# Turning the second head's exponentials on TensorE instead of by DMA in every fourth step of two attentions

## The edit

In every fourth step (u = 3, 7, ...) the DMA turns only the first head. The second head's two float16 halves are turned by eight TensorE transposes of 128x128 against a float16 identity, as a new job "t" two steps after the step's scores, into a projection bank read as 128 x 1,024 float16. VectorE copies the bank to PT. The weighing of that step waits for both, and so does the reuse of the buffers.

```diff
@@ def attention
-    TURNS = 2 if ipa else 1
+    TURNS = [2 if ipa else 1] * (PTS - 1) + [1]
...
+        for u in range(PTS - 1, U, PTS):
+            plan(s0 + u + 2, "t", b, u)
...
@@ block.sync
-                each = 2 // TURNS
-                for h in range(0, 2, each):
+                split = ("t", b, u) in JOB
+                each = 1 if split else 2 // TURNS[0]
+                for h in range(0, 1 if split else 2, each):
                     e = (2 * n + h) % PRING
                     wait(sp, pl_ready, 2 * n + h + each)
                     sp.dma_start_transpose(out=PT[n % PTS][:, h:h + each, :, :].rearrange("p h k n -> p (h k) n"),
...
@@ block.tensor
+            def turn_second(b, u):
+                n = b * U + u
+                wait(pe, pl_ready, 2 * n + 2)
+                o = bank(("t", b, u)).bitcast(F16)
+                for k in range(2 * QT):
+                    last = pe.transpose(o[:, k * P:(k + 1) * P],
+                                        PHL[:, (2 * n + 1) % PRING, k // QT, k % QT * P:(k % QT + 1) * P], identh[:, :])
+                last.then_inc(pj_filled.sem, 1)
+
...
@@ weigh
-                wait(pe, pt_loaded[n % PTS], 16 * TURNS * (n // PTS + 1))
+                wait(pe, pt_loaded[n % PTS], 16 * TURNS[n % PTS] * (n // PTS + 1))
+                if ("t", b, n % U) in JOB:
+                    wait(pe, pj_free, JOB["t", b, n % U] + 1)
...
@@ weights (ScalarE)
                 if n >= PTS:
-                    wait(a, pt_loaded[n % PTS], 16 * TURNS * (n // PTS))
+                    wait(a, pt_loaded[n % PTS], 16 * TURNS[n % PTS] * (n // PTS))
+                    old = ("t", (n - PTS) // U, (n - PTS) % U)
+                    if old in JOB:
+                        wait(a, pj_filled, JOB[old] + 1)
...
@@ low (VectorE)
+                if kind == "t":
+                    wait(v, pj_filled, JOB[u] + 1)
+                    v.tensor_copy(PT[k % PTS][:, 1, :, :].rearrange("p k n -> p (k n)"),
+                                  ps[:, bank_of(u), :].bitcast(F16)).then_inc(pj_free.sem, 1)
```

More of the change, by code:

```diff
@@ L135, in layernorm_stats, with attention @@
     return stat, rest, act
-def attention(nc, tag, X, ident, identb, stats, w, ctx_t, heads, ipa, scratch, x_in=None, routed=None):
+def attention(nc, tag, X, ident, identh, stats, w, ctx_t, heads, ipa, scratch, x_in=None, routed=None):
     HD = heads * DH
@@ L186, in attention @@
     JOB = {u: n for n, u in enumerate(jobs)}
-    HI = {u: n for n, u in enumerate([u for u in jobs if u[0] not in "iy"])}
+    HI = {u: n for n, u in enumerate([u for u in jobs if u[0] not in "iyt"])}
     NV = len(v_jobs) + len(first)
@@ L299, in attention @@
         ipa_v_loaded = ipa_sem("ipa_v_loaded")
-        pt_loaded = [sem(f"pt_loaded{k}", 16 * TURNS * G // PTS) for k in range(PTS)]
+        pt_loaded = [sem(f"pt_loaded{k}", 16 * TURNS[k] * G // PTS) for k in range(PTS)]
         xn_ready = sem("xn_ready", B)
@@ L586, in _ @@
             RUN = {"v": project_v, "x": turn_x, "q": project_q, "k": project_k, "o": turn_out, "y": project_y,
-                   "i": lambda b, k: turn_image(b)}
+                   "i": lambda b, k: turn_image(b), "t": turn_second}
             def scores(n):
@@ L1919, in network @@
         identb = sb("identb", [P, P], BF16)
+        identh = sb("identh", [P, P], F16)
         stats = {
@@ L1939, in _ @@
                 pool.tensor_copy(identb[:, :], ident[:, :])
+                pool.tensor_copy(identh[:, :], ident[:, :])
         tiles = "(t p) d -> p t d"
@@ L1953, in network @@
         ctx_t = chunks(a["ctxT"], P)
-        attention(nc, "A", X, ident, identb, stats, {
+        attention(nc, "A", X, ident, identh, stats, {
             "q": chunks(a["L0_xattn_Wq"], P), "k": chunks(a["wk0"], P), "v": chunks(a["wv0"], P),
@@ L1965, in network @@
         }, routed)
-        attention(nc, "C", X, ident, identb, stats, {
+        attention(nc, "C", X, ident, identh, stats, {
             "q": chunks(a["L1_xattn_Wq"], P), "k": chunks(a["wk1"], P), "v": chunks(a["wv1"], P),
```

## The program it belongs to

```python
# x: (4, 512, 256), ctx_768: (4, 512, 192), heads of 64; 16 heads in L0_xattn, 8 in L1_xattn
q, k, v = _split_heads(q_in), _split_heads(k_in), _split_heads(v_in)
s = jnp.einsum('bhid,bhjd->bhij', q, k) * SCALE
p = jax.nn.softmax(s, axis=-1)
o = jnp.einsum('bhij,bhjd->bhid', p, v)
...
x = x + _L0_xattn_ref(_layernorm(x, axis=-1), ctx_768, ...)      # "A" in the kernel
x = x + _L0_ffn_ref(_layernorm(x, axis=-1), ...)                 # "M"
x = x + _L1_xattn_ref(_layernorm(x, axis=-1), ctx_768, ...)      # "C"
x = x + _L1_ffn_ref(_layernorm(x, axis=-1), ...)                 # "F"
```

## Baseline

| | before |
|---|---|
| time of the profiled execution | 1105.96 us |
| its span in the profile | 1104.2 us |
| PE (TensorE matmul) busy | 914.9 us (83%) |
| PEld (TensorE weight load) busy | 698.9 us (63%) |
| DVE (VectorE) busy | 782.2 us (71%) |
| ACT (ScalarE) busy | 745.7 us (68%) |
| POOL (GpSimd) busy | 623.5 us (56%) |
| DMA queue of SyncE and others (q1), share of 16 engines | 66.6% |
| A_PT<-A_PHL, DMA transposes | 256, 3.4 us from issue to landing |
| C_PT<-C_PHL, DMA transposes | 64, 4.5 us from issue to landing |

### Profiler output for the unedited kernel

The page is one execution under the profiler, slowest core; times in us unless marked ns, Lnnn a source line. Parts: engine busy times, 40 slices in busy tenths (PEclk is TensorE's granted clock), DMA queues, the critical chain, the costliest instruction groups (busy, mean ns, idle before and its releaser), DMA issues. The chain is left out here.

```text
span 1104.2 us, 23943 instructions
## 1 busy us (share of the span) xinstructions
PE 914.9 (83%) x9014; PEld 698.9 (63%) x9014; DVE 782.2 (71%) x1550; ACT 745.7 (68%) x1254; POOL 623.5 (56%) x571
## 2 busy tenths in 40 slices
PE   5887998999999999997518999967888989960686
PEld 4655686767676777675417999955566767760344
DVE  5768778777877786676894444458978786639676
ACT  3387888698878887882533444445797878924686
POOL 2177766776686666772515555333686767813232
PEclk9899999999999999998758999988998999975899
DMA  9479999899989979994912222182899979943011
GB/s 265 164 127 193 160 157 152 153 171 151 163 145 184 158 149 152 149 175 65 321 67 73 77 75 75 58 282 43 173 187 173 168 145 172 173 78 114 6 35 39
DMA packets 433744, 153.57 MB, mean 139 GB/s; under 512 B 406592, under 2 KB 424192, under 8 KB 433600
## 3 DMA queue, kind: packets, MB, share of 16 engines
q1 hardware_dynamic: 429888, 141.82, 66.6%
q0 software_dynamic: 3744, 10.23, 2.9%
HBM read 38.62 MB, written 12.71 MB: 46 GB/s over the span
## 5 line engine op out<-in xcount | busy, mean ns | idle before, releaser
L477 POOL TENSOR_TENSOR A_PHL<-A_pr,A_PHL 128x508 f16<-128x508 f32 x256 | 295.2, 1159 | 134.5 <-ACT A_pr L754 133.6
L753 ACT ACTIVATE A_PHL<-A_ps,A_negmax 128x508 f16<-128x508 f32 x256 | 179.6, 701 | 17.9 <-DVE A_negmax L1003 15.3
L477 POOL TENSOR_TENSOR C_PHL<-C_pr,C_PHL 128x512 f16<-128x512 f32 x128 | 150.5, 1186 | 58.0 <-ACT C_pr L754 57.5
L754 ACT ACTIVATE A_pr<-A_ps,A_negmax 128x508 f32<-128x508 f32 x256 | 181.5, 709 | 0.0
L1003 DVE TENSOR_REDUCE A_negmax<-A_ps 128x2 f32<-128x1016 f32 x128 | 154.3, 1205 | 0.0
L598 PE MATMUL A_ps<-A_K,A_Q 64*128 64x512 f32 x768 | 124.1, 427 | 12.4 <-ACT A_pr L754 9.8
L616 PE MATMUL A_ps<-A_VH,A_PT 128*128 128x65 bf16 (+1 forms) x1024 | 109.5, 197 | 18.9 <-DMA A_PT<-A_PHL 18.6
L616 PEld LDWEIGHTS A_ps<-A_VH,A_PT 128*128 128x128 f16 (+1 forms) x1024 | 93.6, 98 | 47.7 <-DMA A_PT<-A_PHL 29.6
L617 PE MATMUL A_ps<-A_VL,A_PT 128*128 128x64 f16 (+1 forms) x1024 | 108.6, 194 | 0.0
L618 PE MATMUL A_ps<-A_VH,A_PT 128*128 128x65 bf16 (+1 forms) x1024 | 108.3, 195 | 0.0
L753 ACT ACTIVATE C_PHL<-C_ps,C_negmax 128x512 f16<-128x512 f32 x128 | 88.7, 693 | 15.1 <-DVE C_negmax L1003 14.5
(11 more groups left out here) (355 smaller groups left out, 2681.8 us busy)
## 6 DMA issues: line engine op xcount, KB each, us to landing
A_PT<-A_PHL SPq DMA_TRANSPOSE x256, 3.4
M_WINl<-in_L_ffn_w_in SPq DMA_DIRECT2D x4, 1024.0 KB, 11.9
M_WOUTl<-in_L_ffn_w_out SPq DMA_DIRECT2D x4, 1024.0 KB, 12.5
C_yc<-routed_rows SPq DMA_DIRECT2D x8, 512.0 KB, 5.2
ct_split<-A_CT SPq DMA_DIRECT2D x4, 768.0 KB, 4.1
C_CT<-ct_split SPq DMA_DIRECT2D x4, 768.0 KB, 8.0
M_rows<-M_xn SPq DMA_DIRECT2D x4, 512.0 KB, 9.0
out<-X SPq DMA_DIRECT2D x16, 128.0 KB, 1.7
```

Of the source, the lines that this page charges most:

```text
L477: pool.tensor_tensor(PHL[:, e % PRING, 1, 0:KEYS], pr[:, e % RING, 0:KEYS], PHL[:, e % PRING, 0, 0:KEYS], ALU.subtract).then_inc(pl_ready. ...
L753: a.activation(PHL[:, e % PRING, 0, 0:KEYS], o, ACT.Exp, bias=nm[:, n % 4, h:h + 1])
L754: a.activation(pr[:, e % RING, 0:KEYS], o, ACT.Exp, bias=nm[:, n % 4, h:h + 1]).then_inc(p_ready.sem, 1)
```

## A guess before measuring

The prediction took TensorE to bind most steps, the DMA only some. Plus 27 us of work, minus about 10 for DMA waits, minus about 5 for gaps, VectorE either way: about plus 12, so 1121 us, between 1106 and 1136.

## Measured

Run time went up by 0.80%.

The changed kernel took 1119.18 us (median of 7 runs, 1113.93 to 1122.23) against 1108.84 us of the kernel before (median of 7, 1104.75 to 1113.45): a ratio of 1.0080, 95% interval 1.0054 to 1.0106. The change costs 0.8%. The profiled execution after took 1117.42 us, with a span of 1115.7 us.

A forecast was written before the change was run, and what follows sets the result against it.

The forecast's parts named there:

- 27 us for new TensorE work: Eight added transposes, 0.5 to 0.7 us, 32 times in the first attention and 16 in the second: plus 27 us.
- 10 for shorter waits: Less DMA load shortens waits for transposes: minus about 10 us, 7 to 14 in the first attention, almost nothing in the second.
- 5 for filled gaps: The new job, between the Q and K projections, fills a few idle gaps: minus about 5 us.
- the engine that binds: In the first attention TensorE, busy for 95.5 of 100 us, binds most steps and the DMA only some.
- The rival of the forecast: DMA sets the pace of both attentions; an eighth less load gives 3% back: 1093 us; faster by over 0.5%: 0.18.
- priced at 1.2 us: VectorE's copy of 1,024 elements from PSUM, ahead of the next maxima, priced like them: 0.3 us a step.
- the light step between two projections: The new job sits between the Q and K projections, where it fills a few idle gaps: minus about 5 us.
- near 92% busy: VectorE in the second attention, busy for 83% before, gets 0.3 us a step more from the copy: near 92%.

## Afterwards

### Why the prediction was right in its time and wrong in its reasons

The forecast was 1121 us, slower; measured were 1119.18 us, 0.8% slower. The time came out near the forecast, but the sum behind it did not, so the nearness is luck. The sum was 27 us for new TensorE work, less 10 for shorter waits and 5 for filled gaps. What the runs show in its place is three stalls of 2.2 us each behind a shared PSUM bank, 1.5 us at a lower clock next to one of them, about 3 us of TensorE work that was paid for, and nothing measurable from the relief.

- **What bounds the kernel.** The prediction took TensorE, busy for 95 of 100 us in the first attention, as the engine that binds, so that 48 turns would cost 24 to 30 us. The work was sized right: eight transposes took 0.63 us, 30 us in all. That it would cost its length in most steps was the step that failed. A stretch of four steps with one turn took 15.54 us after 15.51 us before, with TensorE busy for 13.84 and 13.73 us. Only where TensorE never stood idle was the turn paid for: seven stretches grew by 3.0 us together, such as one from 13.39 to 13.88 us, which took 13.47 us with one transpose of eight. With three of the 48 turns handed back to the DMA the kernel took 1112.3 us against 1110.1 us before, a ratio of 1.0022 (0.9997 to 1.0046), although 28 us of new TensorE work were still in it. With TensorE's part cut to one transpose of eight and VectorE's copy to 64 columns the kernel took 1122.5 us, so nothing came back in total.
- **What the relief gives.** The prediction gave it about 10 us, from the waits for transposes. The waits did halve, but with the second head's turning left out and nothing in its place the kernel took 1108.3 us against 1107.5 us, a ratio of 1.0002 (0.9969 to 1.0036). In a stretch of four steps that took 15.51 us with and without the relief, the waits for transposes fell from 0.7 to 0.2 us and the wait for the readout of an output behind them grew from 1.21 to 1.79 us. The rival of the forecast, that the DMA sets the pace, falls with it. (Its 1093 us do not follow from its own terms either: 3% of 640 us is 19 us, which leaves about 1090 us.)
- **The copy on VectorE.** It was priced at 1.2 us after the maxima of as many elements; it took 0.68 us, and with 64 columns instead of 1,024 the time stayed at 1119.2 us. The price was too high and the length of the copy had no weight. The Trainium skill, "VectorE: DVE Perf Modes", section "The perf-mode tier table", holds a reduction at one element a cycle and lets a plain copy go at up to twice that from PSUM; the trace agrees, 681 ns against 1221 ns for 1,024 elements.
- **The place of the job.** The prediction counted the light step between two projections as an advantage and never looked at which jobs share it. This is the main cause. Projection jobs take turns in two PSUM banks. In step 25 of the first three batch elements of the first attention, the new job makes a third one for two banks: the turn of the next element's x, the new turn, the turn of an output. The output's turn waits 1.60 us for x's bank; ScalarE, with the output's copy ahead of the exponentials in its queue, stands still for 2.13 us; and the exponentials come 2.51 us after their maxima instead of 0.28 us. The three stretches of four steps around it grew from 13.5 us each to 15.73, 17.25 and 15.75 us, 8.3 us of the 10.7 us by which the steps of the first attention grew. Of the 3.7 us of the second, 1.5 us came ahead of the stall, in a step in which the granted clock was 0.66 (5.07 instead of 3.57 us); whether the new job brought that on is not shown. Both ways were tried: without those three turns the stretches were back at 13.5 us and the loss shrank from a ratio of 1.0080 (1.0054 to 1.0106) to 1.0022 (0.9997 to 1.0046); with those three alone they were at 15.7 to 16.9 us and the kernel took 1126.8 us, a ratio of 1.0160. The stretches follow the three turns exactly; the whole time of the last kernel grew by twice what they explain. No kernel moved the three jobs to a step of their own and kept all 48 turns.
- **The first and the second attention.** The prediction counted the 16 turns of the second like the others and put VectorE there near 92% busy. It was busy for 42.8 of 50 us, 86%. With the change in the first alone the kernel took 1122.4 us (ratio 1.0146), so the first holds the loss. What the turns do in the second is not shown: its steps took 203.9 to 211.5 us in the traces with turns there and 204.3 to 206.5 us in those without.

The order of ScalarE's queue is what turns one wait for a bank into a late step. The Trainium skill, "PSUM — Partial Sum Buffer", section "Engine vs sequencer instructions", says that the queues of ScalarE and VectorE run strictly in order; the trace agrees, with maxima ready at 259.19 us and ScalarE idle until 261.20 us behind a copy that had nothing to do with them.

What stays open: the traces after and before also differ by 6.3 us between the two attentions, and the kernel with the three turns alone lost 16.7 us where its three stretches explain 7.9. Between the last maxima of the first attention and the first gather of the mixture 78.3 us passed before and 84.1 us after, but 79.9 us in the kernel whose VectorE copy was cut to 64 columns, which has every job. No run settles that.

### What to carry to other kernels

Before a job is added to a rotation of buffers, write out the jobs of every step and see which two now share a buffer; a count of the work on each engine doesn't show it, and the crossings between batch elements, where extra jobs meet, are the first place to look. A busy share of 95% over 100 us doesn't say that an engine binds everywhere: here added work cost nothing in a stretch with 1.8 us of idle time and about 0.5 us where there was none, so compare the same short stretch with and without the work. Waits for an engine whose load is cut may only change their name, so the relief has to be tried by itself before it is given a price.

### What the runs showed that was not expected

- Many stretches of four steps repeat to 0.05 us from trace to trace, across kernels too (from step 52: 15.51 and 15.54 us; from step 56: 13.50, 13.47 and 13.46 us), though not all do, while whole runs of one kernel spread over 16 us (1118.89 to 1135.1 with the three turns alone). The place of a loss can be read from single traces that could not have told its size from their totals.
- A stretch with the stall took 15.7 us where TensorE's granted clock stayed at 1.00 and 17.2 us where it read 0.90. A mean of 0.90 is a stretch spent partly at the lower of the two levels (1.2 instead of 2.4 GHz). The low part did not always follow the stall: in the changed kernel it came in the step ahead of it, and with one transpose of eight around its end. It has to be looked up before a stall is charged with it.
- Taking an eighth of the transposes from a DMA that was 0.92 to 0.96 busy, down to about 0.8, changed the time by nothing that could be measured (a ratio of 1.0002, 0.9969 to 1.0036).
